# Attention heads scaled out of PSUM before their parts are added, and TensorE's chunks taken in pairs

## The chip, the cores and the metric

The kernel runs on one core of a Trainium2 chip. The metric is the device time of one execution in microseconds. PE is TensorE (PEld its weight loads), DVE is VectorE, ACT is ScalarE, POOL is GpSimd, SP is SyncE, which issues DMAs here. L690 means line 690 of the kernel before.

## The reference

A transformer layer over 4 sequences of 1024 tokens with 512 channels: layer norm, attention with 16 heads of 32 channels, a residual, then a feed-forward part with 8 low-rank experts. The part that the change touches is the attention itself:

```
scores = jnp.einsum('bhqd,bhkd->bhqk', q, k) * SCALE
scores = jnp.where(tok_mask[None, None], scores, -jnp.inf)
attn = jax.nn.softmax(scores, axis=-1)
ctx = jnp.einsum('bhqk,bhkd->bhqd', attn, v)
```

The mask that these block sizes give is causal by blocks of 64 tokens.

## The kernel before, in words

There are four phases, one after the other: projections of q, k and v, attention, a phase that mixes the heads and routes tokens, and the experts. Only the attention phase (`attention_phase`, L452 to L826) changes.

**Items and chunks.** The phase works through 16 items, one for each sequence and group of 4 heads. An item has two query groups g of 512 queries, and in each the 4 heads h. A head of group g is worked in chunks of 128 keys: 4 chunks for g = 0 and 8 for g = 1, so 48 chunks per item and 768 in all. On the diagonal a chunk is narrower: 512, 384, 256 and 128 queries. Per item 24 chunks are 512 wide and 8 of each other width.

**What happens to a chunk n.** `second_pass` (L780) multiplies k and q into one of 2 PSUM banks. ACT takes the exponential into `prob`, a ring of 16 chunks (L670). The weights go into TensorE as a sum of two 16-bit halves: the high half is read straight out of `prob`, and the low half, `p_lo = prob - high_half(prob)`, is made by POOL (L645), but for two chunks per item that DVE makes (`lo_part`, L711; c = 19 and 35, both 512 wide). `with_v` (L790) then multiplies both halves with v. It runs LAG = 8 chunks behind `second_pass`. v is held in three 16-bit parts, so a head's sum in PSUM has, for each of 4 query tiles, 97 columns: 1 for the softmax's denominator and 3 x 32 for the parts. Heads alternate between two banks (`ps_ctx[:, m % 2]`).

**First pass.** A softmax needs a row maximum. While item i is worked, TensorE also computes item i+1's scores once without the shift (`first_pass`, L764, one chunk per chunk), and DVE takes their maxima (`reduce`, L685 to L690). `ps_first` has 4 banks: a first pass waits until DVE has read the one 4 before it. When a query group is done, DVE reduces and splits the maxima (`write_shift`, L692: L698, L703, L705), TensorE turns them (`shift`, L773), ACT copies them (L659), and SP spreads them by 4 DMAs (L582) into two extra rows of q, so that the second pass comes out shifted. Group 1's shift for item i is turned at c = 3 of item i itself, group 0's for item i+1 at c = 19.

**Closing a head m.** When the head's last chunk is in PSUM, DVE closes it in three steps, each behind one `reduce` of the list: at step n `add_parts` (L716) sums the three parts out of PSUM into `parts` in SBUF, at step n+1 `invert` (L721) takes the reciprocal of the denominators out of PSUM, at step n+2 `divide` (L729) multiplies `parts` with `recip`, both in SBUF, into `ctx_sb`. TensorE may start head m+2 in the same bank when `recip_ready` counts m (L797). There are 8 heads per item, 128 in all.

**What sets the order.** Each engine's instructions are an order written out by hand, one loop per engine; semaphores tie them together. TensorE's order, per chunk n (L815 to L826): second pass of n, first pass of the next item, a shift where one is due, then `with_v` of n - 8. DVE's order (L738): one `reduce`, then a closing step if one is due, then `lo_part` or `write_shift`. POOL does L645 alone. SP loads q and k of coming items (L569, behind `second_done`), v (L576, behind `pv_done`), spreads the shifts (L582, behind `stage_ready`) and stores `ctx_sb` (L588, behind `ctx_ready`).

Of the kernel before, what the change touches and what calls it, by code (L numbers as in the profile page):

```python
# [11 lines left out]
ALU = mybir.AluOpType  # L12
ACT = mybir.ActivationFunctionType
AX_X = mybir.AxisListType.X

P = 128
# [435 lines left out]
def attention_phase(nc, consts, early, qk_cols, v_rows, aux_q, aux_k, ctx_rows, x, w_o, w_ra, w1, w2):  # L452
# [4 lines left out]
    HI, D = 4, 32  # L457
    HG = C // (HI * D)
    ITEMS = B * HG
# [3 lines left out]
    GT, NG = G // P, T // G  # L463
# [3 lines left out]
    VW = 1 + 3 * D  # L467
# [10 lines left out]
    NC = len(second)  # L478
    FG0 = HI * GT
    assert NC == len(first) == 48 and NG == 2  # L480
    LAG, RP, SB, FB = 8, 16, 2, 4
    LO_ON_DVE = tuple(FG0 + 2 * GT * h + GT - 1 for h in (0, 2))
    SHIFT1_AT, SHIFT0_AT = 3, FG0 + 3
# [33 lines left out]
    with Space(nc, "b_") as s:  # L517
# [10 lines left out]
        stage = s.sb("stage", [2 * HI, NG, G], F32R)  # L528
        prob = s.sb("prob", [P, RP, G])
        p_lo = s.sb("p_lo", [P, RP, G], F16)  # L530
        parts = s.sb("parts", [P, 2, GT, D])
        recip = s.sb("recip", [P, 2, GT])
        ctx_sb = s.sb("ctx_sb", [P, 2, TT, W])
        ps_first = s.ps("ps_first", [P, FB, G])
        ps_second = s.ps("ps_second", [P, SB, G])
        ps_ctx = s.ps("ps_ctx", [P, 2, G])
# [9 lines left out]
        second_done, exp_ready = s.sem("second_done"), s.sem("exp_ready")  # L546
        lo_by_dve, lo_by_pool = s.sem("lo_by_dve"), s.sem("lo_by_pool")
        pv_done = s.sem("pv_done")
        parts_ready, recip_ready, ctx_ready = s.sem("parts_ready"), s.sem("recip_ready"), s.sem("ctx_ready")
        ctx_stored = s.sems("ctx_stored", 2 * NG)  # L550
        block = s.block()

# [127 lines left out]
        @block.vector  # L680
        def _(dve):
            nc.vector.memset(shiftc[:].bitcast(mybir.dt.uint32), 0).then_inc(zeroed, 1)
            dve.wait_ge(zeroed, 1)

            def reduce(i, c):  # L685
                g, h, t, part, k0, w = first[c]
                f = NC * i + c
                dve.wait_ge(first_done, f + 1)
                out = negmax[:, h, t:t + 1] if g == 0 else pmax[:, h, t - GT, part:part + 1]
                nc.vector.tensor_reduce(out, ps_first[:, slot(FIRST, f), :w], AX_X, ALU.max, negate=True).then_inc(first_read, 1)  # L690

            def write_shift(i, g):  # L692
                tiles = slice(GT * g, GT * (g + 1))
                if g == 0:
                    dve.wait_ge(first_read, NC * i + FG0)
                else:
                    dve.wait_ge(first_read, NC * i + NC)
                    nc.vector.tensor_reduce(negmax[:, :, tiles], pmax[:], AX_X, ALU.min).then_inc(negmax_made, 1)  # L698
                    dve.wait_ge(negmax_made, i + 1)
                if i >= 1:  # L700
                    dve.wait_ge(shift_in_psum, NG * (i - 1) + g + 1)
                src = negmax[:, :, tiles].rearrange("p h t -> p t h")
                nc.vector.tensor_copy(shiftc[:, tiles, 0:2 * HI:2], src).then_inc(shift_hi_made, 1)  # L703
                dve.wait_ge(shift_hi_made, NG * i + g + 1)
                nc.vector.tensor_tensor(shiftc[:, tiles, 1:2 * HI:2], src, shiftc[:, tiles, 0:2 * HI:2].bitcast(F32),  # L705
                                        ALU.subtract).then_inc(shift_written, 1)

            def lo_part(n):
                r = n % RP
                dve.wait_ge(exp_ready, n + 1)  # L710
                nc.vector.tensor_tensor(p_lo[:, r], prob[:, r], high_half(r), ALU.subtract).then_inc(lo_by_dve, 1)  # L711

            def add_parts(m):
                acc = ps_ctx[:, m % 2, 0:GT * VW].rearrange("p (t w) -> p t w", w=VW)
                dve.wait_ge(pv_done, last_chunk(m) + 1)
                nc.vector.tensor_reduce(parts[:, m % 2], acc[:, :, 1:VW].rearrange("p t (a d) -> p t d a", d=D), AX_X,  # L716
                                        ALU.add).then_inc(parts_ready, 1)

            def invert(m):
                acc = ps_ctx[:, m % 2, 0:GT * VW].rearrange("p (t w) -> p t w", w=VW)  # L720
                nc.vector.reciprocal(recip[:, m % 2], acc[:, :, 0]).then_inc(recip_ready, 1)  # L721

            def divide(m):
                i, g, h = m // 8, m // 4 % 2, m % 4
                dve.wait_ge(parts_ready, m + 1)
                dve.wait_ge(recip_ready, m + 1)
                if h == 0 and i >= 2:
                    dve.wait_ge(ctx_stored[NG * (i % 2) + g], 16 * (i // 2))
                nc.vector.tensor_tensor(ctx_sb[:, i % 2, GT * g:GT * (g + 1), h * D:(h + 1) * D], parts[:, m % 2],  # L729
                                        recip[:, m % 2].unsqueeze(2).broadcast_to([P, GT, D]), ALU.mult).then_inc(ctx_ready, 1)  # L730

            for c in range(NC):
                reduce(0, c)
                if c == FG0 - 1:
                    write_shift(0, 0)
            write_shift(0, 1)

            for n in range(NC * ITEMS + LAG + 4):  # L738
                i, c = n // NC, n % NC
                if i < ITEMS - 1:  # L740
                    reduce(i + 1, c)
                for back, step in enumerate((add_parts, invert, divide)):
                    if n - back in finish_at:
                        step(finish_at[n - back])
                if 2 <= n < NC * ITEMS and (n - 2) % NC in LO_ON_DVE:
                    lo_part(n - 2)
                if i == ITEMS - 1 and c - 2 in SPLIT_AT:
                    raw, hi, lo = early.split_jobs()[SPLIT_AT.index(c - 2)]
                    dve.wait_ge(early.w_hi, SPLIT_AT.index(c - 2) + 1)
                    nc.vector.tensor_tensor(lo, raw, hi.bitcast(F32), ALU.subtract).then_inc(early.w_lo, 1)  # L750
                if i < ITEMS - 1 and c == FG0 - 1:
                    write_shift(i + 1, 0)
                if i < ITEMS - 1 and c == NC - 1:
                    write_shift(i + 1, 1)

        @block.tensor
        def _(pe):
# [6 lines left out]
            def first_pass(i, c):  # L764
                g, h, t, part, k0, w = first[c]
                u, f = i % 2, NC * i + c
                if g == 0 and t == 0:
                    pe.wait_ge(qk_loaded[h], 96 * (i + 1))
                wait_for_slot(FIRST, f)
                nc.tensor.matmul(ps_first[:, slot(FIRST, f), :w], qT[0:MROW, u, h, t * P:(t + 1) * P],  # L770
                                 kT[0:MROW, u, h, k0:k0 + w], start=True, stop=True).then_inc(first_done, 1)

            def shift(i, g):  # L773
                pe.wait_ge(shift_written, NG * i + g + 1)
                wait_for_slot(SHIFT, NG * i + g)
                for t in range(GT):
                    last = nc.tensor.matmul(ps_first[:, slot(SHIFT, NG * i + g), t * P:(t + 1) * P], shiftc[:, GT * g + t], identity_r[:], start=True, stop=True)
                last.then_inc(shift_in_psum, 1)
# [11 lines left out]
            def with_v(n):  # L790
                i, c = n // NC, n % NC
                g, h, kt, t0 = second[c]
                u, m, r = i % 2, 8 * i + HI * g + h, n % RP
                if c == 0:
                    pe.wait_ge(v_loaded[u], 16 * (i // 2 + 1))
                if kt == 0 and m >= 2:
                    pe.wait_ge(recip_ready, m - 1)  # L797
                pe.wait_ge(lo_by_dve if c in LO_ON_DVE else lo_by_pool, lo_count(n))
                for t in range(t0, GT):
                    cols = slice((t - t0) * P, (t - t0 + 1) * P)  # L800
                    nc.tensor.matmul(ps_ctx[:, m % 2, t * VW:(t + 1) * VW], high_half(r)[:, cols], v3[:, u, kt, h],  # L801
                                     start=kt == 0 and t == 0, stop=False, skip_group_check=True)
                    last = nc.tensor.matmul(ps_ctx[:, m % 2, t * VW:t * VW + 1 + 2 * D], p_lo[:, r, cols],  # L803
                                            v3[:, u, kt, h, 0:1 + 2 * D], start=False, stop=False, skip_group_check=True)
                last.then_inc(pv_done, 1)
# [6 lines left out]
                    shift(0, 0)  # L812
            shift(0, 1)
            pe.wait_ge(aux_spread[1], 32)
            for n in range(NC * ITEMS + LAG):  # L815
                i, c = n // NC, n % NC
                if i < ITEMS:
                    second_pass(i, c)
                if i < ITEMS - 1:
                    first_pass(i + 1, c)  # L820
                if c == SHIFT1_AT and 1 <= i < ITEMS:
                    shift(i, 1)
                if c == SHIFT0_AT and i < ITEMS - 1:
                    shift(i + 1, 0)
                if n >= LAG:
                    with_v(n - LAG)  # L826


class Tile:
# [948 lines left out]
```

## Time and profile before

| | |
|---|---|
| median of 3 runs | 2217.09 us (2216.33 to 2217.59) |
| the profiled execution: its own time, its span | 2218.14 us, 2216.2 us |
| attention: POOL's first and last L645 start | 372.7 and 966.5 us of the span |
| busy, share of the span | PE 93%, DVE 72%, ACT 51%, POOL 44% |
| mean granted TensorE clock | 0.966 of full speed |

The span runs from the first to the last instruction; the execution's own time is 1.9 us more. The shares are means over four phases with different limits, so they say little about the attention phase: the profile's slices and windows of that phase have to be read by themselves.

### The profile page before, as it was taken

Reading aid. Unit: us, or ns where it says so; the run is one execution under the profiler, and the core shown is the slowest. Engines: PE = TensorE matmul, PEld = TensorE weight load, DVE = VectorE, ACT = ScalarE, POOL = GpSimd, SP = SyncE. Lnnn points to the kernel's source line nnn. Section 1 sums busy time; section 2 is a strip of 40 time slices with the busy share of each in tenths; the row PEclk is TensorE's granted clock in tenths of the full one; section 3 lists DMA queues with packets and bytes.
Section 4 is the critical chain, followed back from the end, with each engine's and each line's share of the span. In section 5 each row is a group of like instructions: output and inputs, shape, how many; then the busy total and the mean of one; then the engine's idle time right before and its main releaser. Section 6 shows DMA issues by size and latency. Waiting matters only on the chain. (4 is left out here: it accounts for less than half of the span.)

```text
span 2216.2 us, 41391 instructions
## 1 busy us (share of the span) xinstructions
PE 2060.4 (93%) x14952; PEld 1723.7 (78%) x14952; DVE 1590.0 (72%) x3464; ACT 1139.2 (51%) x2299; POOL 977.4 (44%) x1451
## 2 busy tenths in 40 slices
PE   6999967999999999879995999999999999999996
PEld 5777754776667676658884989889989998998895
DVE  6676746999999999837883566666666666666665
ACT  4434332666666666646663444444444544444443
POOL 3555532999999999978770000000000000000001
PEclk9999985999999999979996999999999999999999
DMA  6555457545454445138876011111111112111101
GB/s 208 182 180 183 152 183 165 137 110 136 111 135 113 134 113 150 48 122 301 310 268 184 1 58 53 58 58 53 53 58 58 34 39 58 53 58 58 53 20 34
DMA packets 145404, 248.26 MB, mean 112 GB/s; under 512 B 18224, under 2 KB 70512, under 8 KB 145072
## 3 DMA queue, kind: packets, MB, share of 16 engines
q1 hardware_dynamic: 135984, 220.45, 33.8%
q10 hardware_dynamic: 9216, 25.17, 2.9%
q8 instruction: 118, 1.93, 0.4%
q14 instruction: 86, 0.70, 0.1%
HBM read 146.31 MB, written 96.63 MB: 110 GB/s over the span
## 5 line engine op out<-in xcount | busy, mean ns | idle before, releaser
L645 POOL TENSOR_TENSOR b_p_lo<-b_prob 128x512 f16<-128x512 f32 (+3 forms) x736 | 594.2, 845 | 52.0 <-ACT b_prob L670 52.0
L670 ACT ACTIVATE b_prob<-b_ps_second 128x512 f32<-128x512 f32 (+3 forms) x768 | 376.0, 490 | 181.6 <-PE b_ps_second L787 154.0
L1493 ACT ACTIVATE k_raw<-e_ps_h,e_b_sb 128x256 f32<-128x256 f32 x512 | 240.7, 470 | 423.8 <-PE e_ps_h L1622 423.7
L1610 PEld LDWEIGHTS e_ps_h<-k_w,f_w 128*128 128x128 f32 x3072 | 403.4, 189 | 36.0 <-issue 12.0
L1610 PE MATMUL e_ps_h<-k_w,f_w 128*128 128x256 f32 x3072 | 409.8, 283 | 12.2 <-DMA e_z_lo<-zm_tiles 11.6
L1643 PE MATMUL e_ps_y<-f_w,e_h_hi 128*128 128x512 f32 x1024 | 362.8, 395 | 0.0
L787 PE MATMUL b_ps_second<-b_qT,b_kT 128*128 128x512 f32 (+3 forms) x768 | 327.3, 427 | 8.3 <-DMA b_qT<-b_stage 8.0
L1543 DVE TENSOR_TENSOR k_raw<-k_raw,k_x_in 128x256 f32<-128x256 f32 x256 | 107.9, 421 | 307.7 <-ACT k_raw L1493 307.7
L94 POOL TENSOR_TENSOR e_coef<-e_mean_var,k_norm_consts 128x1 f32<-128x1 f32 x32 | 8.7, 272 | 719.0 <-DVE e_mean_var L1580 719.0
L1502 ACT ACTIVATE e_h_hi<-k_raw 128x256 fp32r<-128x256 f32 (+1 forms) x512 | 266.4, 520 | 84.9 <-DVE k_raw L1545 84.9
L801 PEld LDWEIGHTS b_ps_ctx<-b_v,b_prob 128*128 128x128 bf16 x2304 | 183.5, 98 | 155.4 <-POOL b_p_lo L645 62.5
L801 PE MATMUL b_ps_ctx<-b_v,b_prob 128*128 128x97 bf16 x2304 | 284.2, 212 | 18.7 <-POOL b_p_lo L645 14.5
L770 PE MATMUL b_ps_first<-b_kT,b_qT 112*128 112x512 f32 (+3 forms) x768 | 275.2, 368 | 27.8 <-DMA b_kT<-b_aux_r 20.6
L690 DVE TENSOR_REDUCE b_pmax<-b_ps_first 128x1 f32<-128x512 f32 (+3 forms) x512 | 279.2, 577 | 15.6 <-PE b_ps_first L770 13.1
L803 PE MATMUL b_ps_ctx<-b_v,b_p_lo 128*128 128x65 bf16 x2304 | 264.7, 194 | 0.0
L1643 PEld LDWEIGHTS e_ps_y<-f_w,e_h_hi 128*128 128x128 f32 x1024 | 192.5, 188 | 44.9
L1643 PE MATMUL e_ps_y<-f_w,e_h_lo 128*128 128x512 f32 x512 | 201.9, 394 | 0.0
L1551 DVE TENSOR_TENSOR e_h_lo<-k_raw,e_h_hi 128x512 fp32r<-128x512 f32 x256 | 177.3, 692 | 26.9 <-ACT e_h_hi L1502 2.2
L803 PEld LDWEIGHTS b_ps_ctx<-b_v,b_p_lo 128*128 128x128 f16 x2304 | 193.2, 100 | 0.0
L419 PE MATMUL a_ps_qk<-a_xnT,a_w 128*128 128x512 f32 x768 | 184.1, 396 | 1.7 <-DVE a_xnT L339 1.7
L770 PEld LDWEIGHTS b_ps_first<-b_kT,b_qT 112*128 112x128 f32 x768 | 151.9, 200 | 41.8 <-issue 21.0
L419 PEld LDWEIGHTS a_ps_qk<-a_xnT,a_w 128*128 128x128 f32 x768 | 144.5, 190 | 31.8 <-DVE a_xnT L339 2.1
(152 smaller groups left out, 3572.9 us busy)
## 6 DMA issues: line engine op xcount, KB each, us to landing
qk_cols<-a_qk_sb SPq DMA_DIRECT2D x128, 256.0 KB
b_qT<-qk_cols SPq DMA_DIRECT2D x192, 128.0 KB, 3.1
b_kT<-qk_cols SPq DMA_DIRECT2D x192, 128.0 KB, 3.5
xnT_tiles<-c_xnT ACTq DMA_DIRECT2D x32, 512.0 KB, 4.2
k_w<-xnT_tiles SPq DMA_DIRECT2D x16, 1024.0 KB, 5.2
v_rows<-a_v_sb SPq DMA_DIRECT2D x32, 388.0 KB, 5.8
b_v<-v_rows SPq DMA_DIRECT2D x16, 776.0 KB, 4.8
a_x_sb<-x SPq DMA_DIRECT2D x16, 512.0 KB, 5.7
```

Of the source, the lines that this page charges most:

```text
L419: last = nc.tensor.matmul(ps_qk[:, u, b], w[:, w_, p, c, b * P:(b + 1) * P], xnT[:, g % 2, x_, c], start=k == 0, stop=k == 3 * CT - 1)
L645: nc.gpsimd.tensor_tensor(p_lo[:, r, :w], prob[:, r, :w], high_half(r)[:, :w], ALU.subtract).then_inc(lo_by_pool, 1)
L670: nc.scalar.activation(prob[:, n % RP, :w], ps_second[:, n % SB, :w], ACT.Exp, scale=SCALE).then_inc(exp_ready, 1)
L690: nc.vector.tensor_reduce(out, ps_first[:, slot(FIRST, f), :w], AX_X, ALU.max, negate=True).then_inc(first_read, 1)
L770: nc.tensor.matmul(ps_first[:, slot(FIRST, f), :w], qT[0:MROW, u, h, t * P:(t + 1) * P], kT[0:MROW, u, h, k0:k0 + w], start=True, stop=Tru ...
L787: nc.tensor.matmul(ps_second[:, n % SB, :w], kT[0:KQ, u, h, kt * P:(kt + 1) * P], qT[0:KQ, u, h, g * G + t0 * P:(g + 1) * G], start=True, ...
L801: nc.tensor.matmul(ps_ctx[:, m % 2, t * VW:(t + 1) * VW], high_half(r)[:, cols], v3[:, u, kt, h], start=kt == 0 and t == 0, stop=False, sk ...
L803: last = nc.tensor.matmul(ps_ctx[:, m % 2, t * VW:t * VW + 1 + 2 * D], p_lo[:, r, cols], v3[:, u, kt, h, 0:1 + 2 * D], start=False, stop=F ...
L1493: nc.scalar.activation(h[:, f % 2, k], ps_h[:, bank(t, f), 0:G], ACT.Gelu_apprx_tanh, bias=b1_sb[:, f:f + 1]).then_inc((h0_ready, h1_ready ...
L1502: nc.scalar.activation(h_hi[:, b, slots], h[:, b, slots], ACT.Copy).then_inc(hi_ready, 1)
L1610: nc.tensor.matmul(ps_h[:, b, 0:G], wts.w1[:, w_, c, cols], xT[:, u, :, x_, c], start=first, stop=False, skip_group_check=True)
L1643: last = nc.tensor.matmul(ps_y[:, t.u, j], (h_hi, h_lo)[x_][:, b, 2, rows], wts.w2[:, w_, f], start=f == 0 and q == 0, stop=False, skip_gr ...
```

## The change

DVE's closing of a head: the reciprocal comes first (step n), then a multiplication takes all 3 x 32 columns of each tile out of PSUM times the reciprocal into a new SBUF buffer `scaled` (step n+1), then the three scaled parts are added from SBUF into `ctx_sb` (step n+2). TensorE's bank is given back by the multiplication (`scaled_ready`), no longer by the reciprocal. TensorE's loop takes two chunks at a time: second pass of c, first passes of c and c+1 (with a shift where one is due), second pass of c+1, then `with_v` twice. Cut to its core (in the semaphore list `scaled_ready` takes the place of `parts_ready`):

```diff
-        parts = s.sb("parts", [P, 2, GT, D])
+        scaled = s.sb("scaled", [P, 2, GT, 3 * D])
...
-            def add_parts(m):
+            def invert(m):
                 acc = ps_ctx[:, m % 2, 0:GT * VW].rearrange("p (t w) -> p t w", w=VW)
                 dve.wait_ge(pv_done, last_chunk(m) + 1)
-                nc.vector.tensor_reduce(parts[:, m % 2], acc[:, :, 1:VW].rearrange("p t (a d) -> p t d a", d=D), AX_X,
-                                        ALU.add).then_inc(parts_ready, 1)
-
-            def invert(m):
+                nc.vector.reciprocal(recip[:, m % 2], acc[:, :, 0]).then_inc(recip_ready, 1)
+
+            def divide(m):
                 acc = ps_ctx[:, m % 2, 0:GT * VW].rearrange("p (t w) -> p t w", w=VW)
-                nc.vector.reciprocal(recip[:, m % 2], acc[:, :, 0]).then_inc(recip_ready, 1)
-
-            def divide(m):
+                dve.wait_ge(recip_ready, m + 1)
+                nc.vector.tensor_tensor(scaled[:, m % 2], acc[:, :, 1:VW], recip[:, m % 2].unsqueeze(2).broadcast_to([P, GT, 3 * D]),
+                                        ALU.mult).then_inc(scaled_ready, 1)
+
+            def add_parts(m):
                 i, g, h = m // 8, m // 4 % 2, m % 4
-                dve.wait_ge(parts_ready, m + 1)
-                dve.wait_ge(recip_ready, m + 1)
+                dve.wait_ge(scaled_ready, m + 1)
                 if h == 0 and i >= 2:
                     dve.wait_ge(ctx_stored[NG * (i % 2) + g], 16 * (i // 2))
-                nc.vector.tensor_tensor(ctx_sb[:, i % 2, GT * g:GT * (g + 1), h * D:(h + 1) * D], parts[:, m % 2],
-                                        recip[:, m % 2].unsqueeze(2).broadcast_to([P, GT, D]), ALU.mult).then_inc(ctx_ready, 1)
+                nc.vector.tensor_reduce(ctx_sb[:, i % 2, GT * g:GT * (g + 1), h * D:(h + 1) * D],
+                                        scaled[:, m % 2].rearrange("p t (a d) -> p t d a", d=D), AX_X, ALU.add).then_inc(ctx_ready, 1)
...
-                for back, step in enumerate((add_parts, invert, divide)):
+                for back, step in enumerate((invert, divide, add_parts)):
...
                 if kt == 0 and m >= 2:
-                    pe.wait_ge(recip_ready, m - 1)
+                    pe.wait_ge(scaled_ready, m - 1)
...
-            for n in range(NC * ITEMS + LAG):
+            for n in range(0, NC * ITEMS + LAG, 2):
                 i, c = n // NC, n % NC
                 if i < ITEMS:
                     second_pass(i, c)
-                if i < ITEMS - 1:
-                    first_pass(i + 1, c)
-                if c == SHIFT1_AT and 1 <= i < ITEMS:
-                    shift(i, 1)
-                if c == SHIFT0_AT and i < ITEMS - 1:
-                    shift(i + 1, 0)
-                if n >= LAG:
-                    with_v(n - LAG)
+                for k in (c, c + 1):
+                    if i < ITEMS - 1:
+                        first_pass(i + 1, k)
+                    if k == SHIFT1_AT and 1 <= i < ITEMS:
+                        shift(i, 1)
+                    if k == SHIFT0_AT and i < ITEMS - 1:
+                        shift(i + 1, 0)
+                if i < ITEMS:
+                    second_pass(i, c + 1)
+                for k in (n, n + 1):
+                    if k >= LAG:
+                        with_v(k - LAG)
```

## Rows read from the trace of the kernel before

**Rows 1.** The page's slices: POOL's busy tenths in 40 equal slices.

```profile
POOL 3555532999999999978770000000000000000001
```

**Rows 2.** Windows, 37 us inside the attention phase: length, busy us of each engine, granted clock, DMA.

```profile
737.00:774.00 37.00, 35.26 (x393) 25.87 (x392) 35.77 (x80) 24.51 (x51) 37.00 (x47) 1.00 0.46 123
```

**Rows 3.** The view of line L645 (POOL): when it sat idle, until whom.

```profile
  ACT b_prob L670: 52.0, 1
```

**Rows 4.** The timeline of DVE around L698, in two neighbouring items: start us, us, instruction.

```profile
737.95 0.19 DVE L698 TENSOR_REDUCE b_negmax<-b_pmax 128x16 f32<-128x32 f32 x1
...
774.96 0.19 DVE L698 TENSOR_REDUCE b_negmax<-b_pmax 128x16 f32<-128x32 f32 x1
```

**Rows 5.** Waits, 400 to 900 us: who waited for whom, us in total, times, longest.

```profile
PEld b_ps_ctx L801 <- POOL b_p_lo L645: 47.6, 191, 0.4
...
PEld b_ps_second L787 <- DMA b_qT<-b_stage: 8.8, 14, 1.5
```

**Rows 6.** Groups by shape, four stretches under 0.5 us: one POOL instruction each, mean ns.

```profile
L645 POOL TENSOR_TENSOR b_p_lo<-b_prob 128x256 f16<-128x256 f32 x1 | 0.6, 609 | 0.0
...
L645 POOL TENSOR_TENSOR b_p_lo<-b_prob 128x256 f16<-128x256 f32 x1 | 0.7, 662 | 0.0
...
L645 POOL TENSOR_TENSOR b_p_lo<-b_prob 128x384 f16<-128x384 f32 x1 | 0.8, 825 | 0.0
...
L645 POOL TENSOR_TENSOR b_p_lo<-b_prob 128x384 f16<-128x384 f32 x1 | 0.9, 871 | 0.0
L729 DVE TENSOR_TENSOR b_ctx_sb<-b_parts,b_recip 128x128 f32<-128x128 f32 x1 | 0.6, 598 | 0.0
```

**Rows 7.** The same, 762.2 to 762.9 and 756.0 to 756.4 us, at 512 columns.

```profile
L645 POOL TENSOR_TENSOR b_p_lo<-b_prob 128x512 f16<-128x512 f32 x1 | 1.0, 1034 | 0.0
...
L645 POOL TENSOR_TENSOR b_p_lo<-b_prob 128x512 f16<-128x512 f32 x1 | 1.5, 1488 | 0.0
```

**Rows 8.** Views of single DVE lines: count, duration ns min/median/max, first and last start.

```profile
L729 DVE TENSOR_TENSOR b_ctx_sb<-b_parts,b_recip x128: 281/518/1048, 381.7 to 968.1; 128x128 f32<-128x128 f32 x128
...
L716 DVE TENSOR_REDUCE b_parts<-b_ps_ctx x128: 537/542/559, 380.3 to 967.4; 128x128 f32<-128x384 f32 x128
...
L721 DVE RECIPROCAL b_recip<-b_ps_ctx x128: 163/167/174, 381.1 to 967.8; 128x4 f32<-128x4 f32 x128
```

**Rows 9.** The same view, lines like the two new instructions.

```profile
L359 DVE TENSOR_TENSOR a_turned<-a_ps_qk,a_cos_sb x32: 658/692/693, 22.4 to 306.8; 128x512 f32<-128x512 f32 x32
...
L350 DVE TENSOR_TENSOR a_qk_sb<-a_rot,a_qk_sb x64: 691/835/1109, 28.7 to 312.6; 128x512 fp32r<-128x512 f32 x64
...
L1558 DVE TENSOR_TENSOR e_z<-e_ps_u,k_wr x32: 412/416/425, 1276.2 to 2199.5; 128x256 f32<-128x256 f32 x32
...
L698 DVE TENSOR_REDUCE b_negmax<-b_pmax x16: 186/186/188, 368.3 to 923.0; 128x16 f32<-128x32 f32 x16
...
L703 DVE CAST b_shiftc<-b_negmax x32: 175/179/980, 350.9 to 923.2; 128x16 fp32r<-128x16 f32 x32
```

**Rows 10.** The timeline of PE, 755.2 to 756.2 us.

```profile
755.24 0.48 PE L787 MATMUL b_ps_second<-b_qT,b_kT 128*128 128x512 f32 x1
...
755.56 0.40 PE L770 MATMUL b_ps_first<-b_kT,b_qT 112*128 112x512 f32 x1
...
755.80 0.22 PE L801 MATMUL b_ps_ctx<-b_v,b_prob 128*128 128x97 bf16 x1
```

**Rows 11.** The timeline of DVE at the end of the attention phase.

```profile
967.36 0.56 DVE L716 TENSOR_REDUCE b_parts<-b_ps_ctx 128x128 f32<-128x384 f32 x1 [5.02 <-PE b_ps_ctx L803]
967.83 0.17 DVE L721 RECIPROCAL b_recip<-b_ps_ctx 128x4 f32<-128x4 f32 x1
968.11 0.29 DVE L729 TENSOR_TENSOR b_ctx_sb<-b_parts,b_recip 128x128 f32<-128x128 f32 x1
```

**Rows 12.** Windows of 5 us in the last item, where no first pass runs.

```profile
935.00:940.00 5.00, 3.68 (x36) 2.08 (x34) 4.13 (x8) 3.85 (x8) 5.00 (x6) 1.00 0.00 2
940.00:945.00 5.00, 4.48 (x35) 3.14 (x36) 2.85 (x5) 2.28 (x5) 5.00 (x7) 0.57 0.52 153
```

More of the change, by code:

```diff
@@ L548, in attention_phase @@
         pv_done = s.sem("pv_done")
-        parts_ready, recip_ready, ctx_ready = s.sem("parts_ready"), s.sem("recip_ready"), s.sem("ctx_ready")
+        recip_ready, scaled_ready, ctx_ready = s.sem("recip_ready"), s.sem("scaled_ready"), s.sem("ctx_ready")
         ctx_stored = s.sems("ctx_stored", 2 * NG)
@@ L711, in lo_part @@
                 nc.vector.tensor_tensor(p_lo[:, r], prob[:, r], high_half(r), ALU.subtract).then_inc(lo_by_dve, 1)
-            def add_parts(m):
+            def invert(m):
                 acc = ps_ctx[:, m % 2, 0:GT * VW].rearrange("p (t w) -> p t w", w=VW)
                 dve.wait_ge(pv_done, last_chunk(m) + 1)
-                nc.vector.tensor_reduce(parts[:, m % 2], acc[:, :, 1:VW].rearrange("p t (a d) -> p t d a", d=D), AX_X,
-                                        ALU.add).then_inc(parts_ready, 1)
-            def invert(m):
-                acc = ps_ctx[:, m % 2, 0:GT * VW].rearrange("p (t w) -> p t w", w=VW)
                 nc.vector.reciprocal(recip[:, m % 2], acc[:, :, 0]).then_inc(recip_ready, 1)
             def divide(m):
+                acc = ps_ctx[:, m % 2, 0:GT * VW].rearrange("p (t w) -> p t w", w=VW)
+                dve.wait_ge(recip_ready, m + 1)
+                nc.vector.tensor_tensor(scaled[:, m % 2], acc[:, :, 1:VW], recip[:, m % 2].unsqueeze(2).broadcast_to([P, GT, 3 * D]),
+                                        ALU.mult).then_inc(scaled_ready, 1)
+            def add_parts(m):
                 i, g, h = m // 8, m // 4 % 2, m % 4
-                dve.wait_ge(parts_ready, m + 1)
-                dve.wait_ge(recip_ready, m + 1)
+                dve.wait_ge(scaled_ready, m + 1)
                 if h == 0 and i >= 2:
                     dve.wait_ge(ctx_stored[NG * (i % 2) + g], 16 * (i // 2))
-                nc.vector.tensor_tensor(ctx_sb[:, i % 2, GT * g:GT * (g + 1), h * D:(h + 1) * D], parts[:, m % 2],
-                                        recip[:, m % 2].unsqueeze(2).broadcast_to([P, GT, D]), ALU.mult).then_inc(ctx_ready, 1)
+                nc.vector.tensor_reduce(ctx_sb[:, i % 2, GT * g:GT * (g + 1), h * D:(h + 1) * D],
+                                        scaled[:, m % 2].rearrange("p t (a d) -> p t d a", d=D), AX_X, ALU.add).then_inc(ctx_ready, 1)
             for c in range(NC):
```

## The prediction

> **What bounds the kernel now.** The page's slices come first: POOL, 44% busy over the span, is at nine tenths or more from slice 8 to slice 17, the stretch of the attention phase [rows 1]. A window of one item's length shows every engine there: POOL is busy for 37.00 of 37.00 us, DVE for 35.77, PE for 35.26 (its ends are modelled), at a granted clock of 1.00 [rows 2]. The windows one item earlier and later differ from it by 0.20 us at most, in PE. The view of POOL's line confirms it: between its first start and its last POOL sat idle once, for the 52.0 us ahead of its first chunk [rows 3]. So the period of an item is what POOL needs for its 46 low halves: L698, once per item, starts at 737.95 and again at 774.96, 37.0 us apart [rows 4]. The view of waits agrees: in 500 us PE waited 47.6 us for POOL [rows 5].
>
> POOL's need has two parts: the work, and what DVE takes from it. Groups by shape in stretches that hold one POOL instruction each show this. An undisturbed 256-column chunk took 609 ns, one that ran beside a `divide` 662; at 384 columns it is 825 and 871 [rows 6]. So a `divide` (128 columns, both inputs in SBUF) costs POOL 46 to 53 ns, and itself waits: 281 ns at its shortest, 518 at the median [rows 8]. Beside `lo_part`, also two SBUF inputs but 512 columns, POOL's 512-column chunk took 1488 instead of 1034 ns: 454 ns lost [rows 7]. Twice 454 and eight times 50 is 1.3 us of each 37.0.
>
> **The change, part by part.**
>
> *Closing a head.* Removed: `divide`, eight times per item. POOL gets back 8 x 50 = 0.40 us per item, 16 x 0.40 = 6.4 us in all, if the new steps take nothing from it. I take them to take nothing: the new `divide` reads PSUM and one SBUF operand, as L359 does, which took 658 to 693 ns in all 32 places while POOL worked beside it, where L350, two SBUF inputs of the same size, ran from 691 to 1109 [rows 9]. The new `add_parts` reads one SBUF operand, and the only reduction from SBUF in this phase, L698, took 186 to 188 ns in all 16, 15 of them beside a POOL that never rests [rows 9]. The other end of this price: L703, a copy with one SBUF operand, does wait, up to 980 ns against 175 [rows 9]. If one of the new steps behaved like the old `divide`, at 384 columns POOL's loss lies between 50 and 454 ns; a line through both gives 319. Both new steps are nearer to L359 and L698, which are the same operations, so I take 0 and keep 319 for the rivals.
>
> *DVE's own time.* Before, a close is 542 + 518 + 167 = 1227 ns at the medians [rows 8]. After: the reciprocal 167; the multiplication, 384 columns between L1558 (256 columns, 416 ns) and L359 (512, 692), so 554 by a straight line; the reduction 542 if SBUF reads as PSUM does in L716, or 186 + 352 x 1.08 = 566 by the same slope from L698: I take 554 [rows 8, 9]. That is 1275 ns, 48 more, 0.38 us per item. DVE's 35.77 us become 36.15 in an item that should then last 36.60: still not the bound, with 0.45 us to spare. The chain is no longer by its steps, since each still stands behind one `reduce`. Bounds: the new steps could be 12 ns shorter between them, or dearer by as much as a wait; the point where that matters is in the rivals.
>
> *The bank is given back later*, after the multiplication and no longer after the reciprocal: 554 - 167, some 0.4 us. With g = 0, the next head in that bank begins 5 chunks after the last one closed, three steps behind the close, so PE may wait some tenths of a us there. PE has that time: it now spends it waiting for POOL [rows 5].
>
> *TensorE's pairs.* Between the start of a 512-column second pass (755.24) and the first pass behind it (755.56) lie 0.32 us, between that first pass, also 512 wide, and the product with v (755.80) 0.24 [rows 10]. The 0.08 us more I read as the 32-bit weights of one of the two that nothing hides. In a pair, second-first-first-second, only the foremost follows a short product, so one of two such gaps goes: 24 x 0.08 = 1.9 us of PE per item. It is not on the path: POOL waits for PE nowhere [rows 3], so this falls into PE's wait for POOL. I cost it at nothing; below nothing is excluded for the same reason.
>
> *What is moved past what.* The second pass of an odd chunk moves behind a first pass, some 0.3 us, and ahead of `with_v`; `with_v` of an even one moves behind both. PE at a first pass waits for DVE's `reduce` of four before; queued behind it are now a second pass and two products with v. POOL does not notice: it holds up to 8 chunks, about 6 us of its work, between the second pass and `with_v`. The shift of group 1 now stands ahead of the second pass of c = 3, so that ACT's exponential and its copy of the shift come a few tenths later; SP's four spreads stand behind its load of v, which waits for the same `with_v` as before. PE's wait for them, 8.8 us in 14 items [rows 5], stays, under the same cover. No DMA is added, and POOL's queue holds nothing but L645.
>
> *The end.* The last close is bare. It took 967.36 to 968.40, 1.04 us, with 0.11 us between a step that must be awaited and the next [rows 11]; after: 167 + 110 + 554 + 110 + 554 = 1.50. That is 0.46 us back.
>
> **Sum.** -6.4 + 0.5 = -5.9 us. The profiled execution's 2218.14 us (its span of 2216.2 and 1.9 around it) become 2212.2. That execution lies 1.05 us above the median of the runs, so the median goes from 2217.09 to 2211.2. With 46 or 53 ns per `divide` it is 2211.7 or 2210.8; with half a us for the rest, 2210.3 to 2212.3.
>
> A row shows that POOL's chunk beside a `divide` is 46 to 53 ns longer [rows 6]. The Trainium skill, "SBUF — State Buffer", section "Who interferes with whom", says that VectorE and GpSimd share one pair of ports under an exclusive lock, and the section "SBUF: two separate sides" that it is held for a whole instruction while the other fully blocks. That the wait exists, and that an input in PSUM avoids it, the rows of L350 and L359 bear out; that the loser pays the whole instruction they do not. By the rows the sum is 2211.2; by that sentence of the Trainium skill it would be the last rival's 2204.
>
> **Rivals.**
>
> *DVE takes over (0.18).* Its spare 0.45 us per item is 56 ns per close. If the close costs between 1.33 and 1.38 us, the period ends between 36.60 and 37.0 and the time between 2212 and 2217. For: DVE is 97% busy, and then 99%, and pairs hand it two first passes at once. Against: the durations above are tight, and the old `divide`'s wait of some 240 ns is gone.
>
> *One of the new steps still competes with POOL (0.08), the slower side.* Place: the multiplication or the reduction, eight times per item. Price: POOL +319 ns each, 36.60 + 8 x 0.319 = 39.15 us per item, 2.15 x 16 + 0.5 = 35 us, so 2252. It decides from 50 ns per close upward, where the gain is eaten. For: L703. Against: L698, L359 [rows 9].
>
> *PE's clock falls (0.04).* PE has 1.9 us less to do per item, and in the last item, without first passes, the granted clock fell from 1.00 (2.4 GHz) to a mean of 0.57, mostly the lower level of 1.2 GHz, behind 5 us of which PE was busy for 3.68 [rows 12]. In a steady item it is busy for 35.26 of 37 at 1.00 [rows 2]. If it cost 1 us per item: 2211 + 16 = 2227.
>
> *More comes back (0.08).* Taken as blocking for the whole instruction, a `divide` costs POOL 281 ns, 8 x 0.281 = 2.25 us per item; or PE is a bound that POOL's row hides, and the pairs pay 1.9. Either ends at DVE's 36.15 us: 0.85 x 16 - 0.5 = 13, so 2204. Against: rows 6 measure the price directly, and POOL has no gap that a faster PE could close. The first of the two is the lock as that page of the Trainium skill states it, taken at its word. That the pairs do nothing at all for the time is my forecast itself.
>
> **How the numbers follow.** Forecast 0.62; the rivals 0.18, 0.08, 0.04 and 0.08. The bound between a difference and none is 0.2% of 2217.09, 4.4 us, about what a measurement of this kernel can tell: 2212.7 below, 2221.5 above. The forecast lies 1.5 us beyond it; I count 0.04 of its 0.62 as falling short. Faster: 0.58 + 0.08 = 0.66. Same: 0.18 + 0.04 = 0.22. Slower: 0.08 + 0.04 = 0.12. The range holds forecast and DVE's taking over (0.80 together): 2209 to 2217.5, with half a us to a us at the ends for the terms' own spread.
>
> **What would show it.** Right: POOL still without a gap, an item 36.6 us long, 609 and 825 ns for every 256- and 384-column chunk that `lo_part` and `write_shift` leave alone, the two new DVE lines near 554 ns with hardly any spread, PE's wait for POOL larger than 47.6 us in 500. Wrong: POOL with gaps behind ACT (then DVE or PE bounds), chunks longer beside the new steps, or a clock below 1.00 inside the phase.

## The result, and the profile after

The changed kernel takes 2273.61 us (median of 4 runs, 2270.17 to 2279.76), the kernel before on the same chip 2217.34 (4 runs): a ratio of 1.0257, 95% interval 1.0234 to 1.0281. It is 56 us slower, where 6 us faster was forecast; the range ended at 2217.5. Here and below, times are medians of all runs and ratios are of the fast ones: one run of g4, its longest, counts as slow and is left out of its ratio.

The first thing to look at is POOL, which bounded the kernel before [rows 1 to 3]: the page's slices of the kernel after, and its row for POOL's line.

```profile
POOL 3455424989989989896773000000000000000001
...
L645 POOL TENSOR_TENSOR b_p_lo<-b_prob 128x512 f16<-128x512 f32 (+3 forms) x736 | 586.3, 833 | 114.0 <-ACT b_prob L670 112.6
```

Eights stand among the nines, and POOL now sat idle for 112.6 us until ACT, where it was 52.0 us, all of it ahead of the first chunk [rows 3]. The other 60 us are gaps inside the phase. Windows of one period each (columns as in [rows 2]) show their size:

```profile
697.00:738.00 41.00, 34.10 (x389) 27.66 (x388) 39.50 (x78) 23.89 (x50) 36.63 (x47) 0.92 0.41 107
738.00:779.00 41.00, 34.45 (x408) 29.05 (x409) 40.19 (x84) 24.12 (x52) 36.73 (x48) 0.96 0.45 118
```

POOL is busy for 36.63 us, the 36.60 of the forecast, but an item lasts 41.0 us. Nearly all of the 4.4 us between them is one gap. The waits, 400 to 900 us, name who waits for whom, in a circle:

```profile
ACT b_prob L670 <- PE b_ps_second L787: 199.1, 330, 6.4
PEld b_ps_first L777 <- DVE b_shiftc L705: 77.2, 24, 5.3
PE b_ps_first L777 <- DVE b_pmax L690: 57.3, 12, 5.0
POOL b_p_lo L645 <- ACT b_prob L670: 54.2, 21, 4.3
...
PEld b_ps_ctx L801 <- POOL b_p_lo L645: 3.1, 19, 0.2
```

POOL waits for ACT, ACT for PE, PE's shift for DVE. PE's wait for POOL, 47.6 us before [rows 5], has all but gone. What DVE was doing, its timeline shows:

```profile
705.29 0.68 DVE L690 TENSOR_REDUCE b_negmax<-b_ps_first 128x1 f32<-128x512 f32 x1
706.01 5.67 DVE L703 CAST b_shiftc<-b_negmax 128x16 fp32r<-128x16 f32 x1
711.71 0.18 DVE L705 TENSOR_TENSOR b_shiftc<-b_negmax,b_shiftc 128x16 fp32r<-128x16 f32 x1
```

The copy of 16 elements at the head of `write_shift`, 0.18 us in most places, took 5.67. Three more timelines, of PE, ACT and POOL around it, close the circle:

```profile
707.42 0.52 PE L770 MATMUL b_ps_first<-b_kT,b_qT 112*128 112x512 f32 x2
712.63 0.66 PE L777 MATMUL b_ps_first<-b_identity_r,b_shiftc 128*128 128x128 f32 x2 [4.70 <-DVE b_pmax L690]
```

```profile
707.62 0.60 ACT L670 ACTIVATE b_prob<-b_ps_second 128x512 f32<-128x512 f32 x1 [0.25 <-PE b_ps_second L787]
714.29 0.60 ACT L670 ACTIVATE b_prob<-b_ps_second 128x512 f32<-128x512 f32 x1 [6.07 <-PE b_ps_second L787]
```

```profile
699.54 12.10 POOL L645 TENSOR_TENSOR b_p_lo<-b_prob 128x256 f16<-128x256 f32 x17
715.98 6.20 POOL L645 TENSOR_TENSOR b_p_lo<-b_prob 128x512 f16<-128x512 f32 x7 [4.34 <-ACT b_prob L670]
```

POOL works without a gap until 711.64, when it has no more (its rows begin and end with the window asked for); the copy ends at 711.68. In the meantime POOL has begun six more chunks. PE, which needs the shift for its next matmul (L777), has done nothing since 708; ACT gets nothing for 6.07 us; POOL starts again at 715.98. So DVE is let in only when POOL is out of work, and POOL is out of work because PE waits for DVE. In this execution 13 of the 15 copies for group 0 inside the phase took 4.9 to 5.7 us. Of the 60 us of gaps, 56 are the 13 behind these copies, twelve of 4.34 us and one of 3.66; less the 6 us that the chunks got back, that leaves the 54 us by which POOL's line now lasts longer (372.9 to 1020.6 us, before 372.7 to 966.5).

The new steps themselves, in the views of their lines (count, ns min/median/max, as in [rows 8, 9]):

```profile
L716 DVE RECIPROCAL b_recip<-b_ps_ctx x128: 160/170/184, 379.6 to 1021.5; 128x4 f32<-128x4 f32 x128
...
L721 DVE TENSOR_TENSOR b_scaled<-b_ps_ctx,b_recip x128: 535/544/558, 380.0 to 1021.7; 128x384 f32<-128x384 f32 x128
...
L729 DVE TENSOR_REDUCE b_ctx_sb<-b_scaled x128: 571/581/595, 381.0 to 1022.3; 128x128 f32<-128x384 f32 x128
...
L703 DVE CAST b_shiftc<-b_negmax x32: 174/178/5686, 351.1 to 979.5; 128x16 fp32r<-128x16 f32 x32
```

Neither the multiplication nor the reduction shows a wait: from their shortest to their longest it is 23 and 24 ns. The loss is in a line that the change does not touch.

### The profile page after: what moved, and what is told of

It reads as the page before. It is cut to its first block and busy times, and to the rows that moved or that the text cites. A ratio compares the mean times of both kernels' runs of the same rounds, so it can differ in the third digit from the quotient of the medians.

```text
span 2268.1 us, 41291 instructions
## 1 busy us (share of the span) xinstructions
PE 2038.8 (90%) x14952; PEld 1755.8 (77%) x14952; DVE 1640.6 (72%) x3464; ACT 1128.1 (50%) x2299; POOL 969.6 (43%) x1451
## 5 line engine op out<-in xcount | busy, mean ns | idle before, releaser
L645 POOL TENSOR_TENSOR b_p_lo<-b_prob 128x512 f16<-128x512 f32 (+3 forms) x736 | 586.3, 833 | 114.0 <-ACT b_prob L670 112.6
L670 ACT ACTIVATE b_prob<-b_ps_second 128x512 f32<-128x512 f32 (+3 forms) x768 | 366.5, 490 | 262.1 <-PE b_ps_second L787 248.8
L787 PE MATMUL b_ps_second<-b_qT,b_kT 128*128 128x512 f32 (+3 forms) x768 | 308.7, 406 | 17.8 <-DMA b_qT<-b_stage 16.2
L770 PE MATMUL b_ps_first<-b_kT,b_qT 112*128 112x512 f32 (+3 forms) x768 | 219.4, 371 | 31.2 <-DMA b_kT<-b_aux_r 20.6
L801 PE MATMUL b_ps_ctx<-b_v,b_prob 128*128 128x97 bf16 x2304 | 239.5, 214 | 6.0 <-POOL b_p_lo L645 4.2
L803 PE MATMUL b_ps_ctx<-b_v,b_p_lo 128*128 128x65 bf16 x2304 | 228.8, 197 | 0.0
L787 PEld LDWEIGHTS b_ps_second<-b_qT,b_kT 128*128 128x128 f32 x768 | 152.6, 200 | 32.8 <-DMA b_qT<-b_stage 16.8
```

The costliest lines, as they stand in the source:

```text
L645: nc.gpsimd.tensor_tensor(p_lo[:, r, :w], prob[:, r, :w], high_half(r)[:, :w], ALU.subtract).then_inc(lo_by_pool, 1)
L670: nc.scalar.activation(prob[:, n % RP, :w], ps_second[:, n % SB, :w], ACT.Exp, scale=SCALE).then_inc(exp_ready, 1)
L787: nc.tensor.matmul(ps_second[:, n % SB, :w], kT[0:KQ, u, h, kt * P:(kt + 1) * P], qT[0:KQ, u, h, g * G + t0 * P:(g + 1) * G], start=True, ...
```

## The experiments

Ratios are to the kernel before on the same chip, with a 95% interval. "The port" is what DVE and POOL cannot both use: DVE's instructions with two SBUF inputs (L705, `lo_part`, the old `divide`) and the copy L703 need it, as their waits show. Those are lines of the kernel after; in the rows of other runs the copy stands at L703 to L706, the subtraction behind it two lines further, and `lo_part` at L711 to L718. The cuts of code leave out buffers and semaphores.

**Which half of the change, and which instruction.** Theory A: the copy cannot get the port until POOL is dry. Theory B: PE's pairs bring PE to the shift too early.

*e1_close*: the new closing alone; PE's loop as before.

> The new closing of heads alone, TensorE one chunk at a time as before. Theory A (the copy at the head of group 0's write_shift, two of whose neighbours no longer compete with POOL, comes while POOL is in mid-instruction and is then not served until POOL runs dry): the copy takes 5 to 6 us once per item here too, POOL idles some 4 us per item, time 2265 to 2280 us. Theory B (the pairs: TensorE stops at a shift with a second pass queued behind it, and POOL runs dry for that): no such waits here, 2211 to 2214 us, the old forecast for the closing.

1.0266 (1.0249 to 1.0283), 2276.42 us. The copy in the groups of DVE, 400 to 900 us (count, busy us, mean ns):

```profile
L703 DVE CAST b_shiftc<-b_negmax 128x16 fp32r<-128x16 f32 x25 | 59.2, 2367 | 0.9
```

*e2_pairs*: the pairs alone; the closing as before.

> The pairs alone, heads closed as before. Theory A: the copy never waits for more than one POOL instruction (under 1.1 us), POOL without gaps, 2214 to 2219 us. Theory B: POOL runs dry once per item for some 4 us, 2260 to 2285 us.

0.9996 (0.9987 to 1.0006). The same row:

```profile
L703 DVE CAST b_shiftc<-b_negmax 128x16 fp32r<-128x16 f32 x28 | 6.8, 244 | 1.0
```

The closing makes the whole loss, the pairs change nothing: B is out.

*e3_copy*: the copy written as a reduction with one SBUF input.

```diff
-nc.vector.tensor_copy(shiftc[:, tiles, 0:2 * HI:2], src)
+nc.vector.tensor_reduce(shiftc[:, tiles, 0:2 * HI:2], src.unsqueeze(3), AX_X, ALU.max)
```

> The whole change, with the copy in write_shift written as a reduction by maximum over an axis of one element (the same numbers out of the same buffers, one SBUF operand, an operation that was never seen to wait). Theory A: the wait goes, that line takes under 0.3 us, POOL without gaps, period 36.6 us, 2209 to 2214 us. Theory B: TensorE still stops at the shift, 2260 to 2280 us.

1.0265 (1.0249 to 1.028): A's forecast missed. Two rows show why:

```profile
L705 DVE TENSOR_TENSOR b_shiftc<-b_negmax,b_shiftc 128x16 fp32r<-128x16 f32 x24 | 76.9, 3202 | 0.8
...
L703 DVE TENSOR_REDUCE b_shiftc<-b_negmax 128x16 fp32r<-128x16 f32 x24 | 4.4, 183 | 0.8
```

The reduction does not wait, but the subtraction behind it does. It is not the copy, but whatever asks for the port there first.

*e4_later*: group 0's `write_shift` two steps later (`c == FG0 + 1`).

> The whole change, with group 0's write_shift two steps of DVE's list later (behind the reduce of c = 17 instead of 15; TensorE takes its shift at c = 19). Theory A with the phase deciding: the copy comes at another moment of a POOL instruction; if it meets the end of one it takes 0.18 us and the time is 2209 to 2214, if it comes in the middle of one it waits 4 to 6 us and the time stays 2260 to 2280. Theory B: the shift is ready later by 1.5 us, so TensorE stops for longer, 2270 to 2300.

1.0266 (1.025 to 1.0283); the copy takes 3.4 to 4.5 us there in all 15 items. Two steps do not matter.

**Count or place.** Theory C: DVE waits when POOL has begun some 14 instructions since DVE last held the port. Theory P: the place is to blame, group 0's short chunks.

*f1_touch*: DVE adds two unused columns at step 7, so that it holds the port once more before the copy. *f2_untouch*: in its place a reduction with one SBUF input.

```diff
+if i < ITEMS - 1 and c == 7:
+    nc.vector.tensor_tensor(touch[:, 2:3], touch[:, 0:1], touch[:, 1:2], ALU.add)      # f1
+    nc.vector.tensor_reduce(touch[:, 2:3], touch[:, 0:2], AX_X, ALU.add)               # f2
```

> The whole change, and one more instruction per item on DVE at the step of c = 7: a sum of two single SBUF columns that nothing uses. Theory C (count: a DVE instruction that needs the port shared with POOL is served at the next boundary of POOL's instructions only if POOL has started at most 13 since DVE last held it; from 15 on it waits until POOL runs dry): the new instruction is served, the group-0 shift then comes some 8 instructions later and waits for one at most; POOL without gaps, period 36.7 us, 2210 to 2215 us. Theory P (place: it is the two-port steps among group 0's short chunks that cannot get in): the shift still waits 5 us, 2265 to 2280.

> The same place in DVE's list, but a reduction of two neighbouring columns: one SBUF operand, an operation that never waited. The control for a mere shift of DVE's timing. Theories C and P: no change, L703 waits 5 to 6 us, 2265 to 2280 us. If any delay at that place heals it: 2210 to 2220.

f1: 1.0293 (1.0274 to 1.0311); f2: 1.0261 (1.0245 to 1.0277). In f1 the sum of one column itself waits, 5.0 us in the mean, though DVE had held the port 7 POOL instructions earlier, for 16 elements: C, as written, missed. In 3 of the 12 items below the sum was let in within 1 us, and there the copy took 4.9 us instead; P missed too, as the copy was not late in the others and the time lies above its range.

```profile
L755 DVE TENSOR_TENSOR b_touch<-b_touch 128x1 f32<-128x1 f32 x12 | 60.3, 5023 | 0.0
```

f2 is the control: its reduction took 145 ns each time, and the copy waited as in the kernel after.

*f3_lo_early*: DVE's first low half at chunk 8 (`LO_ON_DVE = (2 * GT, ...)`), before group 0's shift. *f4_no_port*: `write_shift` out of four reductions with one SBUF input each.

> The whole change, with the first of DVE's two low halves taken from c = 8 instead of 19 (both 512 wide; no instruction more or less). Theory C: lo_part is now served before group 0's shift, which waits for one POOL instruction at most; but from that shift to the low half of c = 35 POOL starts some 20 instructions, so the long wait moves to L711, 2255 to 2285 us. Theory P: group 0's L703 still waits 5 us, L711 never more than one instruction, 2265 to 2280.

> The whole change, with write_shift's copy and difference written as four reductions of one SBUF operand each (the difference as a sum over a pair of the value and the negated high half). Theory C: the long wait moves to L711, once or twice per item (30 and 16 POOL instructions apart), 2265 to 2345 us. Theory P: nothing is left that waits long, 2207 to 2214.

f3: 1.0398 (1.0369 to 1.0427); f4: 1.0246 (1.0231 to 1.0261); f3's 2310.18 us lie above C's range as well. In both the shift is no longer late, and `lo_part` is. The first row is f3's, the second, in a fence of its own, f4's:

```profile
L711 DVE TENSOR_TENSOR b_p_lo<-b_prob 128x512 f16<-128x512 f32 x24 | 91.6, 3817 | 0.0
```

```profile
L718 DVE TENSOR_TENSOR b_p_lo<-b_prob 128x512 f16<-128x512 f32 x25 | 92.4, 3695 | 0.0
```

P is out: the long wait goes to another line, at another step, in other chunks.

**What the old closing did.** Theory D, from these traces: POOL must be held up now and then. The 16-element instructions lengthen no POOL instruction that shows; the old `divide` did, by 46 to 53 ns [rows 6], eight times per item. Without it, the theory goes, POOL's subtractions run unbroken, and after 14 or more DVE is shut out until POOL is dry. Theory H: the number of old closings counts; C now stands for the number of requests, wherever they are. The next two kernels close four of eight heads the old way.

```diff
+OLD = (3, 5, 6, 7)      # g1_half_good
+OLD = (0, 1, 2, 4)      # g2_half_bad
+if m % 8 in OLD: ...    # add_parts, invert, divide of the kernel before
```

> The kernel after, but heads 3, 5, 6 and 7 of each item are closed the old way: their 192-column product of two SBUF inputs then falls at DVE's steps 26, 42, 2 and 10 of the 48. Theory D: what decides is the number of POOL instructions since POOL was last really held up (an instruction lengthened by 25 ns or more by DVE, or POOL out of work). After 13 or fewer, DVE gets the port at the next boundary; after 14 or more, it waits until POOL runs dry. In all traces so far the waits of microseconds had runs of 14 to 29 and the short ones, nearly all, 13 or fewer. With the products at these four steps no run before the small copies of group 0 and group 1 is over 13: no DVE instruction waits over 1 us, POOL's idle time goes back from 114 us to under 55, the period of an item is 36.7 to 37.0 us, and the time 2206 to 2219 us. Theory C (the number of times DVE asks for the port counts, wherever they are) and theory H (the number of old closings counts) both give this kernel and the next one the same time.

> As the last kernel, with as many old closings, but of heads 0, 1, 2 and 4: their products fall at steps 14, 18, 22 and 34, and from step 37 round to step 14 of the next item nothing holds POOL up for 22 or more of its instructions. Theory D: the copy at step 47 or 15, or the product at step 14, waits 3 to 7 us once per item, until POOL is dry; period 39.5 to 42 us, time 2255 to 2300 us. Theories C and H: the same time as the last kernel, within 5 us.

g1: 0.9986 (0.9977 to 0.9995); g2: 1.0351 (1.0337 to 1.0366). The same work, 81 us apart. (The expectations call the old product 192 columns wide; its rows show 128.) The old products' line in either (ns min/median/max):

```profile
L746 DVE TENSOR_TENSOR b_ctx_sb<-b_parts,b_recip x64: 273/450/1053, 391.6 to 965.2; 128x128 f32<-128x128 f32 x64
```

```profile
L746 DVE TENSOR_TENSOR b_ctx_sb<-b_parts,b_recip x64: 271/454/7010, 383.0 to 1029.2; 128x128 f32<-128x128 f32 x64
```

In g2 the product at step 14, after some 20 POOL instructions without a break, takes 6.8 to 7.0 us in 14 items. C and H are out.

*g3_wide* and *g4_narrow*: the kernel after with three unused sums of two SBUF inputs per item, of 128 columns and of 1.

```diff
+if i < ITEMS - 1 and c in (5, 13, 45):
+    nc.vector.tensor_tensor(touch[:, 2, 0:128], touch[:, 0, 0:128], touch[:, 1, 0:128], ALU.add)   # g3; g4: 0:1
```

> The kernel after, with three sums of two SBUF inputs of 128 columns that no result uses, at steps 5, 13 and 45 of each item but the last. Each holds POOL up by some 50 ns, as the old 192-column products did. Theory D: they break POOL's runs before the copies at steps 47 and 15, so nothing waits over 1 us; the period is 36.9 to 37.6 us (DVE has up to 0.9 us more work in an item), the time 2210 to 2230 us. Theory C: also no long wait. That the old closing itself, not the hold, is what was missing: 2270 us or more.

> The same three sums at the same steps, 1 column wide: they ask for the port as often, but do not lengthen a POOL instruction by a time that shows (0 to 10 ns). Theory D: POOL's runs are not broken, and one of the three sums or of the copies waits 3 to 7 us in each item; 2265 to 2295 us. Theory C (the number of requests counts): as the last kernel, 2210 to 2230 us.

g3: 1.0104 (1.0077 to 1.013), 2242.17 us; g4: 1.0129 (1.0093 to 1.0164), 2255.46. Neither range was met. In g3 no port-taking line waited over 1.6 us, but the sums took more of DVE than the 0.9 us per item that I had allowed:

```profile
L755 DVE TENSOR_TENSOR b_touch<-b_touch 128x128 f32<-128x128 f32 x39 | 28.0, 719 | 0.0
```

3 x 0.72 us on an engine with 0.45 to spare: DVE was busy for 488 of 500 us, and half the items lasted 38 to 42 us. That the one brings about the other is my reading; no run separates it. In g4 a sum waited for microseconds 4 times in 15 items, and no copy took over 1.2 us: three narrow sums per item cut the loss to some 35 us, and why they did is open. Inconclusive, so one dose instead of three:

*h1_one_good* and *h2_one_bad*: one head in eight the old way, 6 (its product at step 2) or 7 (step 10). *h3_wide_one* and *h4_narrow_one*: no old head, one unused sum at step 2, of 128 columns or of 1.

```diff
+OLD = (6,)              # h1; h2: (7,)
+if i < ITEMS - 1 and c == 2:                    # h3; h4: 0:1
+    nc.vector.tensor_tensor(touch[:, 2, 0:128], touch[:, 0, 0:128], touch[:, 1, 0:128], ALU.add)
```

> The kernel after, but one head in eight, head 6 of each item, is closed the old way; its product of two SBUF inputs falls at DVE's step 2. Theory D: the product comes after about 10 POOL instructions since the 512-column instruction of step 37, and is served at the next boundary; it holds POOL up by some 50 ns, so that the copy of group 0 at step 15 comes after about 10 again. No DVE instruction waits over 1.6 us, the period is 36.6 to 36.8 us, and the time 2209 to 2220 us, at or below the kernel before. That one old closing in eight is too little: 2255 us or more.

> As the last kernel, but head 7 is closed the old way and not head 6: the same one product per item, at step 10. Theory D: it comes after 15 or more unbroken POOL instructions and waits itself, until POOL is dry, 4 to 7 us per item; period 40 to 43 us, time 2260 to 2300 us. If the place within the item does not matter: as the last kernel, within 5 us.

> The kernel after, all heads closed the new way, with one unused sum of two SBUF inputs of 128 columns at step 2 of each item but the last. DVE gets some 0.7 us more work in an item and not the 2.2 us of the three sums, which is under what POOL leaves it. Theory D: the sum is served, holds POOL up by some 50 ns, and the copy at step 15 is served too: no wait over 1.6 us, period 36.6 to 37.0 us, 2209 to 2224 us.

> The same sum at the same step, 1 column wide: the same request for the port, but POOL is not held up by a time that shows. Theory D: the sum is served, the run goes on, and the copy at step 15 comes after some 20 unbroken POOL instructions and waits 3 to 6 us until POOL is dry; period 40 to 42 us, time 2260 to 2290 us. If what helps in the last kernel is that DVE got the port once, or DVE's later place, and not that POOL was held up: as the last kernel, within 5 us.

| | us | ratio |
|---|---|---|
| h1 | 2213.65 | 0.9983 (0.9973 to 0.9994) |
| h2 | 2274.56 | 1.0256 (1.0237 to 1.0275) |
| h3 | 2213.81 | 0.9992 (0.9974 to 1.001) |
| h4 | 2271.70 | 1.0236 (1.0216 to 1.0255) |

All four as theory D has it. The product of h1, then that of h2:

```profile
L746 DVE TENSOR_TENSOR b_ctx_sb<-b_parts,b_recip x16: 293/377/1055, 414.6 to 960.8; 128x128 f32<-128x128 f32 x16
```

```profile
L746 DVE TENSOR_TENSOR b_ctx_sb<-b_parts,b_recip x16: 293/6272/6286, 415.0 to 1030.3; 128x128 f32<-128x128 f32 x16
```

One old closing per item, of the next head and so eight steps later, costs 61 us more. The copy in h3, then in h4, where one single instruction differs:

```profile
L705 DVE CAST b_shiftc<-b_negmax x32: 176/310/948, 352.2 to 923.1; 128x16 fp32r<-128x16 f32 x32
```

```profile
L705 DVE CAST b_shiftc<-b_negmax x32: 176/258/5246, 351.5 to 980.0; 128x16 fp32r<-128x16 f32 x32
```

The same sum in the same place helps with 128 columns and not with 1. In h1 and h3 POOL's line sat idle for 55.7 and 55.4 us, only 2.1 and 1.4 of them behind its first chunk and all of these in the first item; from then on an item lasts 36.62 us. The row of h1:

```profile
  ACT b_prob L671: 55.7, 3
```

**Whose hold, and how long.** *i1_pool_own*: one instruction more on POOL and none on DVE. *i2_middle*: h3's sum with 64 columns.

```diff
+if n % NC == 3 and n >= NC:                     # i1, ahead of POOL's subtraction
+    nc.gpsimd.memset(pause[:], 0.0)
```

> The kernel after, with one instruction more on POOL and none on DVE: POOL sets one column of a buffer that nothing reads to 0, ahead of its chunk 3 in each item but the first, some 10 POOL instructions before the copy of group 0 at step 15. Theory D holds that an unbroken run of POOL's subtractions is what shuts DVE out, but not whether the break must come from DVE's hold. If any break in POOL's stream does (D1): the copy is served, no wait over 1.6 us, period 36.6 to 36.9 us, 2208 to 2225 us. If only a hold by DVE, or POOL out of work, does (D2): the copy waits 4 to 5.5 us per item as in the kernel after; period 41 us, 2265 to 2285 us.

> The sum at step 2 with 64 columns, between the 128 that kept the port reachable and the 1 that did not. 16 columns, as in the copy, lengthened no POOL instruction by over 10 ns, 128 by some 50 ns. Theory D ties the two together: where this sum lengthens a POOL instruction by 25 ns or more, the copy at step 15 is served and the time is 2208 to 2222 us; where by less than 10 ns, the copy waits 4 to 5.5 us per item and the time is 2260 to 2285 us. A hold without a served copy, or the other way round, would speak against it.

i1: 1.0248 (1.023 to 1.0266). The memset took 94 ns of POOL each time, and the copy still waited:

```profile
L706 DVE CAST b_shiftc<-b_negmax x32: 175/185/5724, 351.2 to 980.9; 128x16 fp32r<-128x16 f32 x32
```

So this instruction of POOL's own did not help (D2). i2: 0.9999 (0.9983 to 1.0015), 2219.39 us: the copy of group 0 took under 0.5 us in 13 items, and 3.8 and 5.2 us in the first two.

```profile
L705 DVE CAST b_shiftc<-b_negmax x32: 175/320/5185, 352.5 to 930.5; 128x16 fp32r<-128x16 f32 x32
```

But does 64 columns hold POOL up? The 384-column chunk beside the sum, in groups of a stretch with one instruction, of h3, i2 and h4 in turn:

```profile
L646 POOL TENSOR_TENSOR b_p_lo<-b_prob 128x384 f16<-128x384 f32 x1 | 0.9, 873 | 0.0
```

```profile
L646 POOL TENSOR_TENSOR b_p_lo<-b_prob 128x384 f16<-128x384 f32 x1 | 0.8, 827 | 0.0
```

```profile
L646 POOL TENSOR_TENSOR b_p_lo<-b_prob 128x384 f16<-128x384 f32 x1 | 0.8, 822 | 0.0
```

873 ns beside 128 columns, 827 beside 64, 822 beside 1, and undisturbed 825 [rows 6]. The 64 columns lengthen nothing and help nevertheless, in 13 of 15 items: here theory D fell. What tells these cases apart is not that POOL is held up, but for how many columns DVE takes the port: at the same place 64 and 128 (i2, h3) help and 1 (h4) does not. The count further down adds 512 to the one side and 16 to the other.

## Why the prediction was wrong, point by point

- **What bounds the kernel**: POOL, as read. With the port reachable (h1, h3) an item lasts 36.62 us, the forecast's 36.60. Each of the two keeps one hold of some 50 ns per item, with which the forecast's own sum gives 36.65, so the price of a `divide` to POOL was right.
- **Closing a head** is where it failed. That the new steps take nothing of the port was right: 535 to 558 and 571 to 595 ns, no waits. (L359's 32 places were read as all beside a working POOL; 27 of them were.) What failed is the step that a removed `divide` only gives POOL 8 x 50 ns back: 0.40 us less per item in the sum, 4.0 us more in the runs (41.0 for 37.0). The same instruction, eight times per item, kept the port within DVE's reach for the copies of `write_shift` (e1, h1, h2), and the sum had no term for that. The text had quoted the copy's 980 ns [rows 9], but as a price that a new step might have; it asked what `divide` took from POOL, and never who else on DVE needed the port and why that one got it so soon.
- **DVE's own time**: 170 + 544 + 581 = 1295 ns at the medians, against 1275; the reduction was 27 ns dearer than taken. It decides nothing: h1 reached 36.62 us with it.
- **Pairs, and what is moved**: nothing, as forecast (e2).
- **The end**: the last close ran from 1021.46 to 1022.85 us, 1.39 for the 1.50 expected.
- **The rivals**: "one of the new steps still competes" named the copy among its reasons, and 2252 was the nearest number, but its mechanism did not occur: neither new step competes, and POOL's chunks were not longer. DVE did not take over and no more came back: in h1 it was busy for 490.80 of the 500 us, POOL for all 500.00. No rival had an engine kept waiting over many instructions. The clock, 0.92 and 0.96 in the windows above, was below 1.00 (2.4 GHz) in windows in which PE stood for 5 us at the shift; in h1, from 400 to 900 us, it is 1.00.
- **What would show it wrong** was right: POOL with gaps behind ACT.

The prediction weighed the Trainium skill, "SBUF — State Buffer", section "SBUF: two separate sides", by which whichever of the two engines starts first gets the shared pair of ports for the whole instruction, while the other fully blocks. Read as a wait for one POOL instruction at most, that would be 1.03 us at 512 columns [rows 7]; this reading is mine. The trace has 5.67 us, in which POOL began six more. The measurement decides: beside a stream of POOL instructions that never pauses, DVE can be passed over again and again.

## What to carry to other kernels

An instruction that costs another engine something may also be what lets a third instruction through: before removing contention on a shared resource, list who else asks for it, and when they last got it. Where DVE and POOL share SBUF and POOL runs back to back, look in the longest of each short DVE line (a median can hide it) for waits of several POOL instructions, and keep so many of DVE's wider port-taking instructions that POOL begins no more than some 13 between one of them and the next instruction that needs the port (the count below). Here one old closing in eight, in the right place, gave 3.7 us over the kernel before (h1; 1.3 to 6.0 by its interval); in the wrong place it cost 57.

## What the runs showed of the hardware

- A DVE instruction that needs the port can wait through 4 to 9 POOL instructions, taking 2.8 to 7.8 us, until POOL has nothing left; so ended all 175 long waits of the twenty traces. Counted: of DVE's 2,097 such instructions that met a working POOL, 1,829 came when POOL had begun at most 13 instructions since it was dry or since DVE last took the port for 64 columns or more; 2 of these waited so long. Of 127 that came after 14 to 20, 42 did, and of 141 after 21 or more, 131; the ten others lie in the first and the last item. So there is no sharp bound: by this count h1's second `lo_part` was let in after 19, 13 times, and h2's product was not after 17, 14 times. The time since then sorts the cases no better than the count.
- What the port costs POOL in most places: 0 to 3 ns for 1, 16 or 64 columns, 46 to 55 for 128, some 450 for 512, worked out from the starts of neighbouring POOL instructions.
- Reductions with one SBUF input, and a product of PSUM with SBUF, never waited (186, 581 and 544 ns).
- Open: what state in the chip grows while POOL's subtractions run on, and is undone by 64 columns of DVE (in 13 of 15 items), not by 16, and not by POOL's own memset. No trace shows it, nor why g4's three sums of 1 column took off over a third of the loss. Nor was a width between 16 and 64 tried.
